# The Toeplitz term of a mixing matrix summed on TensorE in two fp16 parts

## What was changed

The Toeplitz matrix is split into two fp16 parts once, ahead of the iterations: ScalarE copies the high part, VectorE subtracts for the low part. `mix_of` starts its sum in PSUM with two matmuls that bring in these parts by the scaled identity `times[.., 0, ..]`, and then adds all four products of parts for each head into the same 17 columns, in place of two products side by side over 34. ScalarE copies the sum out with the scale 1/S, where VectorE had two operations per tile. Of the seven images of the spread of `mix`, VectorE has five and ScalarE two, from four and three.

```diff
@@ -157,6 +157,7 @@
         blocks16 = sb("blocks16", [RMAX, RMAX], F16)
         unit16 = sb("unit16", [RMAX, ROWS], F16)
         xm = sb("xm", [RMAX, TILES, HEADS, ROWS])
+        toep16 = sb("toep16", [RMAX, 2, C], F16)
         mix = sb("mix", [RMAX, TILES, HEADS, ROWS])
         mixbd = sb("mixbd", [RMAX, TILES, HEADS, RMAX])
         farl = sb("farl", [128, RMAX], BF16)
@@ -276,7 +277,7 @@
 
         ACT_BLOCKS = [2] * (TILES - 1) + [1]
         A_ACT_BLOCKS = [3] * (TILES - 1) + [1]
-        MIX_ACT_BLOCKS = [3] * (TILES - 1) + [1]
+        MIX_ACT_BLOCKS = [2] * (TILES - 1) + [1]
         block = ctx.enter_context(nc.Block())
 
 
@@ -473,6 +474,9 @@
                     turned(s)
                 if s == 1:
                     wvo_out()
+                if s == 3:
+                    act.wait_ge(toep_loaded, 32)
+                    nc.scalar.copy(toep16[:, 0], toep.rearrange("p h c -> p (h c)")).then_inc(toep_high, 1)
                 if s >= 2:
                     spread_a(s - 2)
                 if s == TILES:
@@ -551,6 +555,12 @@
                     else:
                         spread_x(t - 1, it * TILES + (TILES + t))
 
+            def mix_out(t):
+                r = slice(0, R[t])
+                act.wait_ge(mix_done, t + 1)
+                nc.scalar.activation(mix[r, t], ps[r, B_MIX(t), 0:C].rearrange("p (h c) -> p h c", c=ROWS), ACT.Copy,
+                                     scale=1.0 / S).then_inc(mix_ready, 1)
+
             def spread_mix(t):
 
                 r = slice(0, R[t])
@@ -571,10 +581,14 @@
             spread_q(TILES - 1, total)
             for t in range(1, TILES - 1):
                 first_x(t, done + t + 1)
+                if t == 3:
+                    mix_out(0)
                 spread_x(t - 1, total + t)
             first_x(4, done + 5)
+            mix_out(1)
             spread_mix(0)
             spread_mix(1)
+            mix_out(2)
 
             def gelu(t, half):
                 act.wait_ge(up_done, 2 * t + half + 1)
@@ -617,8 +631,10 @@
             spread_x(4, total + 5)
             attT_out(1)
             attT_out(2)
+            mix_out(3)
             z_out(0)
             spread_mix(3)
+            mix_out(4)
             gelu(0, 0)
             pick_out(0)
             gelu(0, 1)
@@ -768,6 +784,8 @@
             nc.vector.tensor_reduce(peak[:, :], peaks[:, :], AX, ALU.max).then_inc(peak_ready, 1)
             parts_of_a(TILES - 1)
             spread_a(TILES - 1)
+            dve.wait_ge(toep_high, 1)
+            tt(toep16[:, 1], toep.rearrange("p h c -> p (h c)"), toep16[:, 0], ALU.subtract).then_inc(toep_low, 1)
             dve.wait_ge(peakT_done, 1)
             nc.vector.tensor_reduce(peak1[:, :], bank(B_PEAK, 1, PER_TILE), AX, ALU.max).then_inc(peak1_ready, 1)
             dve.wait_ge(peakb_done, 1)
@@ -822,17 +840,6 @@
                     else:
                         spread_x(t - 1, it * TILES + (TILES + t))
 
-            def mix_out(t):
-
-                r = slice(0, R[t])
-                if t == 0:
-                    dve.wait_ge(toep_loaded, 32)
-                dve.wait_ge(mix_done, t + 1)
-                halves = bank(B_MIX(t), R[t], 2 * C).rearrange("p (s h c) -> p s h c", s=2, c=ROWS)
-                stt(mix[r, t], halves[:, 0], 1.0 / S, toep[r], ALU.mult, ALU.add).then_inc(mix_half, 1)
-                dve.wait_ge(mix_half, t + 1)
-                stt(mix[r, t], halves[:, 1], 1.0 / S, mix[r, t], ALU.mult, ALU.add).then_inc(mix_ready, 1)
-
             def spread_mix(t):
 
                 r, n = slice(0, R[t]), BLOCKS[t] - MIX_ACT_BLOCKS[t]
@@ -855,12 +862,9 @@
                 second_x(t, total + t + 1)
                 spread_x(t, total + t + 1)
             second_x(3, total + 4)
-            mix_out(0)
             spread_mix(0)
-            mix_out(1)
             spread_mix(1)
             second_x(4, total + 5)
-            mix_out(2)
             spread_mix(2)
 
             def attention_out(t):
@@ -919,7 +923,6 @@
             normalise_h2(0)
             spread_x(4, total + 5)
             attention_out(1)
-            mix_out(3)
             choose(0)
             normalise_h2(1)
             attention_out(2)
@@ -927,7 +930,6 @@
             choose(1)
             pick_hidden(0, 0)
             normalise_h2(2)
-            mix_out(4)
             pick_hidden(0, 1)
             spread_mix(4)
             attention_out(3)
@@ -1230,11 +1232,15 @@
                     pe.wait_ge(xl_ready, TILES * (ITERS + 1))
                 if t == 4:
                     pe.wait_ge(mix_ready, 1)
-                halves = ps[:, B_MIX(t), 0:2 * C].rearrange("p (s h c) -> p s h c", s=2, c=ROWS)
+                if t == 0:
+                    pe.wait_ge(toep_low, 1)
+                for i in range(2):
+                    mm(ps[:, B_MIX(t), 0:C], times[r, 0, :], toep16[r, i, :], start=(i == 0), stop=False)
                 for k in range(HEADS):
                     for i in range(2):
-                        last = mm(halves[:, :, k, :], bd[r, t, i, k, :], aT16[r, t, :, k, :],
-                                  start=(i == 0), stop=(i == 1))
+                        for j in range(2):
+                            last = mm(ps[:, B_MIX(t), k * ROWS:(k + 1) * ROWS], bd[r, t, i, k, :], aT16[r, t, j, k, :],
+                                      start=False, stop=(k == HEADS - 1 and i + j == 2))
                 last.then_inc(mix_done, 1)
 
             for t in range(TILES - 1):
```

More of the change, by code:

```diff
@@ L217, in vit_layer @@
         mix_done, att_done, zt_done, gate_done = (sem(n) for n in ("mix_done", "att_done", "zt_done", "gate_done"))
-        mix_half = sem("mix_half")
+        toep_high, toep_low = sem("toep_high"), sem("toep_low")
         up_done, pickT_done, pickb_done, ffn_done = (sem(n) for n in (
```

## The program it belongs to

```python
def _pinv(a, iters=6):
    z = jnp.swapaxes(a, -1, -2) / (col * row)
    for _ in range(iters):
        az = a @ z
        z = 0.25 * z @ (13.0 * I - az @ (15.0 * I - az @ (7.0 * I - az)))
    return z
...
    out = a12 @ (attn3 @ v)
    res = jax.lax.conv_general_dilated(v, res_kernel, (1, 1), ((16, 16), (0, 0)), feature_group_count=8, ...)
    out = out + res
...
h = tok(x)
h = h + attn(_layernorm(h))
h = h + ffn(_layernorm(h))      # top 2 of 8 experts, gelu
```

## The kernel as it stood

| | before |
| --- | --- |
| median of 3 runs | 141.62 us (140.82 to 142.82) |
| profiled execution | 141.91 us, span 139.9 us |
| TensorE busy (matmuls) | 129.3 us, 92% |
| VectorE busy | 116.6 us, 83% |
| ScalarE busy | 102.3 us, 73% |
| GpSimd busy | 18.8 us, 13% |
| chain that ended last | PE 50%, DVE 35%, ACT 7%, issue 5% |

### One profiled run, no edit

The page is one execution under the profiler, slowest core; times in us unless marked ns, Lnnn a source line. Parts: engine busy times, 40 slices in busy tenths (PEclk is TensorE's granted clock), DMA queues, the critical chain, the costliest instruction groups (busy, mean ns, idle before and its releaser), DMA issues.

```text
span 139.9 us, 7056 instructions
## 1 busy us (share of the span) xinstructions
PE 129.3 (92%) x3007; PEld 109.2 (78%) x3007; DVE 116.6 (83%) x314; ACT 102.3 (73%) x303; POOL 18.8 (13%) x44
## 2 busy tenths in 40 slices
PE   5998989989996999989899999999998999999983
PEld 2566857746544999989899999999996776688762
DVE  0167898779986999999899999999999988988651
ACT  1735565776877999998899999999987936633430
POOL 7347250840000000000000000000000132011000
PEclk9999996899999599999999999999999999999999
DMA  4997000000000000000000000000000000000000
GB/s 130 360 317 173 5 0 0 7 2 5 0 0 5 5 5 0 5 5 5 0 0 5 0 0 0 0 0 0 5 5 0 7 5 0 2 5 9 9 9 18
DMA packets 3364, 3.86 MB, mean 28 GB/s; under 512 B 1999, under 2 KB 2255, under 8 KB 3344
## 3 DMA queue, kind: packets, MB, share of 16 engines
q1 hardware_dynamic: 2914, 2.96, 7.1%
q10 hardware_dynamic: 430, 0.60, 1.4%
HBM read 3.43 MB, written 0.14 MB: 26 GB/s over the span
## 4 chain that ended last, share of the span: by engine, by line
PE 50%; DVE 35%; ACT 7%; issue 5%; POOL 0%; DVEq 0%; ACTq 0%; POOLq 0%
PE ps L1186 13%; DVE qbd L269 10%; DVE bd L269 9%; PE ps L983 4%; DVE x L788 4%; PE ps L1093 3%; DVE q L798 3%; PE ps L1295 3%; PE ps L1087 2%; DVE score L697 2%; PE ps L1316 2%; PE ps L1334 2%; ACT bd L425 2%; PE ps L1103 1%; PE ps L1171 1%
## 5 line engine op out<-in xcount | busy, mean ns | idle before, releaser
L425 ACT ACTIVATE bd<-x,cst 119x272 f16<-119x272 f16 (+1 forms) x63 | 30.6, 531 | 0.8 <-DVE x L788 0.5
L1186 PE MATMUL ps<-q,qbd 119*128 119x34 f16 (+1 forms) x960 | 29.3, 178 | 0.5 <-issue 0.5
L269 DVE TENSOR_TENSOR bd<-x,blocks 119x1360 f16<-119x1360 f16 (+1 forms) x35 | 29.3, 838 | 0.2
L1186 PEld LDWEIGHTS ps<-q,qbd 119*128 119x128 f16 (+1 forms) x960 | 27.6, 96 | 0.7 <-issue 0.7
L1186 PE MATMUL ps<-x,bd 119*128 119x34 f16 (+1 forms) x960 | 27.9, 180 | 0.0
L1186 PEld LDWEIGHTS ps<-x,bd 119*128 119x128 f16 (+1 forms) x960 | 27.4, 97 | 0.0
L425 ACT ACTIVATE qbd<-q,cst 119x272 f16<-119x272 f16 (+1 forms) x54 | 26.5, 538 | 0.0
L269 DVE TENSOR_TENSOR qbd<-q,blocks 119x1360 f16<-119x1360 f16 (+1 forms) x30 | 24.9, 833 | 0.0
L366 POOL TENSOR_TENSOR rstd<-powarg,exponent 119x1 f32<-119x1 f32 (+1 forms) x5 | 3.8, 753 | 94.1 <-DVE powarg L874 94.1
L1171 PE MATMUL ps<-units,times 119*128 119x170 f16 (+1 forms) x60 | 14.2, 237 | 0.3 <-issue 0.3
L1087 PE MATMUL ps<-times 128*128 128x384 f16 x49 | 10.8, 327 | 0.0
(11 more groups left out here) (146 smaller groups left out, 253.4 us busy)
## 6 DMA issues: line engine op xcount, KB each, us to landing
x_sb<-x_l_dram SPq DMA_DIRECT2D x4, 357.0 KB, 5.9
p<-p_dram SPq DMA_DIRECT2D x1, 320.0 KB, 7.0
cst<-cst_dram ACTq DMA_DIRECT2D x1, 303.5 KB, 4.0
p<-p_dram SPq DMA_DIRECT2D x1, 262.0 KB
p<-p_dram ACTq DMA_DIRECT2D x2, 128.5 KB, 6.2
p<-p_dram SPq DMA_DIRECT2D x1, 256.0 KB, 5.9
x_sb<-x_l_dram SPq DMA_DIRECT2D x1, 204.0 KB, 7.4
p<-p_dram SPq DMA_DIRECT2D x1, 192.0 KB, 2.6
```

Source lines behind the costliest of these rows:

```text
L269: return engine_tt(dst[r, t, :, :, 0:n * ROWS].rearrange("p s h (g c) -> p (s h) g c", c=ROWS), src[r, t].rearrange("p s h c -> p (s h) c" ...
L425: last = nc.scalar.activation(dst[r, t, :, :, ROWS * g:ROWS * g + ROWS].rearrange("p s h c -> p (s h) c"), src[r, t].rearrange("p s h c -> ...
L1186: last = mm(out, spread_parts[r, t, i, k, :], parts[r, t, :, k, :], start=False, stop=(k == HEADS - 1 and i + j == 2))
```

## Forecast, written ahead of the run

It took TensorE, almost without a gap where the change acts, as the bound: 0.8 us to the third tile's attention, 1.2 us for mixes 3 and 4 and 0.3 us ahead, less 0.2 us absorbed, gave 143.7 us (142.0 to 145.2).

## Measured

Slower: a run takes 1.7% more time than it did.

| | before | after |
| --- | --- | --- |
| median of 6 runs | 142.38 us | 145.36 us (143.49 to 146.72) |
| ratio, 95% interval | | 1.0174 (1.0105 to 1.0243) |
| profiled execution | 141.91 us, span 139.9 us | 143.49 us, span 141.4 us |
| PE, DVE, ACT busy | 129.3, 116.6, 102.3 us | 131.3, 115.4, 102.2 us |
| chain that ended last | PE 50%, DVE 35%, ACT 7% | PE 72%, DVE 17%, ACT 5% |

The ratio is taken over the undisturbed runs alone, which is why it is smaller than the quotient of the two medians. Applied to the 141.62 us measured first, it gives 144.1 us.

A forecast was written before the change was run, and what follows sets the result against it.

The forecast's parts named there:

- its largest term: Longer mixes on TensorE: 0.8 us let through to the third tile's attention, plus 1.2 us for mixes 3 and 4.
- 0.6 us of TensorE per mix: Each tile's mix: 32 weight loads instead of 16 add 0.44 us, two Toeplitz matmuls about 0.15 us.
- how much of it gets through: Behind the first mix: 0.8 of 1.4 us from the first three mixes, 1.2 us in full from mixes 3 and 4.
- The other way that the forecast named: Packed stretch: VectorE's relief of 0.6 us per tile comes through, added matmuls hide; about 140.5 us, no separate chance given.
- +0.3 us ahead of the iterations: VectorE's low-part subtraction, directly before the peak's reduction, delays the scale that everything waits for by 0.3 us.

The follow-up runs named there:

- the second trace of the changed kernel: The changed kernel traced again with no edit, against the kernel before: ratio 1.0111 (1.0044 to 1.0179), first mix to last result 36.07 us.

## Review

### Why the prediction was right in its size, and where its steps missed

The forecast was 143.7 us, 2.1 us above 141.62 us, with a range of 142.0 to 145.2 us. The measured ratios for the change were 1.0174 (1.0105 to 1.0243), 1.0111 (1.0044 to 1.0179) and 1.0144 (1.0013 to 1.0276), which on 141.62 us is 143.2 to 144.1 us. (The plain median of the first six runs, 145.36 us, stands beside 142.38 us for the kernel before in the same comparison.) The direction and the size came out. The sum behind it did not: its largest term was nearly three times too big, and a term of the same order, not shown to belong to the change, made up for it.

**The main cause: TensorE's mixes became longer on TensorE's own path.** A mix, the product of the inverse with the attention matrix for one of five tiles, went from 16 matmuls to 34. From the first mix to the second it was 1.42 us and is 1.94 us, +0.52 us. I call the time from the first mix's first weight load to the start of the last result the tail. At a whole clock it was 33.68 us before and 34.38 to 34.47 us with the change. Two edits show that the mixes' length is what costs. With the mixes alone made that long in the kernel before, and VectorE and ScalarE left as they were, the tail became 35.15 us, +1.47 us. Of this 0.48 us goes with a gap ahead of the second mix that no length of a mix explains, so that about 1.0 us is left (an estimate). With the mixes alone made short in the changed kernel the tail fell by 1.5 us, from 36.1 to 34.6 us, in traces that all had a stretch of half clock behind the third mix. The five mixes hold 5 x 0.52 = 2.6 us of new matmul time; what comes through depends on the waits that it can hide in.

**The step "0.6 us of TensorE per mix" held in its mechanism.** It was argued from the number of weight loads and not from columns. It measured 0.52 us, since the two matmuls for the convolution's term add only 0.09 us and not 0.15 us. 32 products over 17 columns took 0.91 us of loads, and 32 over 34 columns 0.92 us: halving the columns gave nothing. The Trainium skill ("TensorE: Matmul & The Clock Gate", section "Back-to-back issue gap") gives one and the same spacing for all matmuls of 1 to 64 columns, about 25 ns, in its table for matmuls taken by themselves. The trace agrees in kind: with a weight load for each it was 0.92 / 32 = 29 ns at 34 columns and 28 ns at 17.

**The step that failed is how much of it gets through.** The forecast let 2.0 us through behind the first mix (0.8 from the first three mixes and 1.2 "in full" from the last two). It was 0.70 to 0.79 us in the three traces of the changed kernel with a whole clock there (one of them with VectorE's subtraction moved). Point by point in the first pair of traces:

- To the first attention: 1.4 us were expected, 0.83 us came. The second mix cost nothing, since its place, 0.91 us with the wait for the next spread, took 0.93 us now.
- Of that, 0.28 us was left at the fourth mix and not 0.8 us. TensorE used to wait 0.53 us there for ScalarE's copy of the attention, and the time hid in this wait. The forecast gave the shorter spreads of ScalarE as the reason why some hides. They are the smaller part of it: from the first attention to the fourth mix it was 4.29 us before, 3.84 us with the long mixes and ScalarE's old spreads, and 3.74 us with the change.
- The fourth and fifth mix cost 0.67 us and not 1.2 us. The stretch looked full, 12.23 of 12.60 us, but a wait of 0.17 us for VectorE's spread went away, and each mix cost 0.5 us.
- Behind them another 0.25 us came back. TensorE had waited 0.34 us for VectorE's choice of the experts, and now comes late enough to find it done. That isn't VectorE's relief from two reads of each mix: the wait went away just so with the long mixes and VectorE's old work.

Together: 0.83 - 0.55 + 0.67 - 0.25 = 0.70 us. So the added matmuls hid in waits that were there before. The other way that the forecast named, that the relief of VectorE comes through and the added matmuls hide, was half right: they hide in part, and the relief is worth little as far as these traces tell. The changed kernel's tail, 34.43 us on average, is 0.7 us below the 35.15 us of the long mixes alone, but 0.48 us of that is the gap told above, which leaves 0.2 us, from one trace of the one against three of the other.

**The step "+0.3 us ahead of the iterations" was right but for its size.** The forecast put VectorE's new subtraction ahead of a scale, the reciprocal of a maximum, that all of the iterations wait for. It measured 0.21 to 0.22 us. With the copy and the subtraction alone added to the kernel before, the scale came 0.21 us later. With the subtraction moved behind the reciprocal, into time in which VectorE waits, the delay was gone.

**What was missing is TensorE's clock.** The tail's 0.75 us and the 0.2 us ahead make 0.95 us, 0.7%. The times say 1.1 to 1.7%; two of their three intervals hold 0.7% too, the first doesn't. Every trace has one to three spells, stretches in which the granted clock is 0.5, mostly about 3.4 us long. Behind the third mix such a spell costs 1.7 us. It fell there in two of five traces of the changed kernel (one with the subtraction moved counted in), and in none of four traces with VectorE's and ScalarE's old work. From the start of the iterations to the last result, the three traces without the new mixes and without the relief average 92.23 us, and the five of the changed kernel 93.64 us. That is +1.41 us, and with the 0.2 us ahead +1.6 us, or 1.1%. The iterations have no part in it (58.54 us on average in both); 0.75 us is the tail at a whole clock and 0.66 us the two spells. That spells cost this is shown. That the change draws them there is not: two of five against none of four can be chance (with the mixes short and the relief kept it was two of two), and what makes one fall there stays open. Apart from these, the start of the iterations scatters from 45.13 to 48.38 us in ten of the eleven traces, and that is in every single time too.

So the total came out near the forecast since 2.0 us for the tail in place of 0.75 us made up for 0.7 us of clock that the sum didn't have. That the two nearly cancel is luck.

### What to carry to other kernels

Before moving a sum onto TensorE, count its matmuls, not their columns: at 17 or 34 columns each one costs its place behind a 128-wide weight load, 28 to 29 ns here, so splitting one product over 34 columns into two over 17 doubles the price. Price added work by its own engine's path and then look for each wait that it can hide behind; a stretch that reads 97% busy still hid part of what was added. Where single runs scatter by 1%, take a stretch between two fixed instructions from several traces: here, at a whole clock, it repeated to 0.1 us for one kernel and told parts apart that the timed ratios could not. But follow the rows of such a stretch too before its length is given to one cause: one trace had a gap of 0.42 us in it that no edit explains, and the waits that went away went away with either set of work on VectorE and ScalarE.

### What the runs showed of the hardware that was not expected

- TensorE's granted clock falls to 0.5 (1.2 GHz) in spells, also in a stretch where it never idled. Ahead of the spell at 107 us in the second trace of the changed kernel it was busy 3.00 of 3.00 us:

```profile
104.00:107.00 3.00, 3.00 (x112) 3.00 (x109) 2.71 (x6) 2.36 (x10) 0.00 (x0) 0.98 0.03 5
107.00:111.00 4.00, 4.00 (x26) 2.19 (x23) 1.41 (x3) 1.14 (x6) 0.00 (x0) 0.59 0.00 0
```

  The Trainium skill ("TensorE: Matmul & The Clock Gate", section "HAM oscillation — how this bites in real kernels") puts such falls down to idle gaps of TensorE; these rows don't agree. Other spells did stand behind idle time: the one at 46 us in the kernel before followed 3 us with TensorE busy for 1.91 us, and those near 107 us with the short mixes 3 us with 2.64 and 2.45 us.
- What half clock costs depends on where it falls. 3.4 us of it on the filler and the attention behind the third mix cost 1.7 us. In the iterations, with one spell of about 3.4 us in each of ten traces, the same code took from 57.88 to 59.47 us. With 27 us of it ahead of them, the scale came at 52.54 us and not at 42.61 us, which is 0.36 us per us.
- The spells' places differ between executions of one kernel (23 and 46 us, or 8.6 to 35.9 and 56 us), so one trace each of before and after can differ in code that neither changed, by 0.68 us in the first pair here.
